# Layer 2's experts fed by a slot table and gathers; layer 3's key preparation placed in layer 2's router

## The diff under test

Layer 2 builds the slot table that layer 4 builds (`slot_table(1)`), POOL gathers 4 tiles for each of the 8 experts and writes 4 tiles for each in one queue, and the scatters, the slot loads and the clearing of the scatter table are gone. SP writes the normalised rows to HBM as a table before. PE prepares 12 of layer 3's 16 key heads ahead of the router's sums, then the last 4 heads and the values, then the products that place the slots. The null key of masked positions is added inside the key product, by a product of rank one, and the clearing of the value blocks stands ahead of the router on DVE.

```diff
@@ sync, sparse_experts
                 if l == 1:
-                    sp.wait_ge(scattered, 16 * 2 * T)
-                    for k in range(2):
-                        expert_slots(l, k, k)
+                    for b in range(B):
+                        sp.wait_ge(f_xn, T * 1 + (b + 1) * TPB)
+                        sp.dma_start(slots[1][0:NTOK, :].rearrange("(t p) d -> p t d", p=P)[:, b * TPB:(b + 1) * TPB, :],
+                                     RW[:, 0, b * TPB:(b + 1) * TPB, :]).then_inc(x_table, 16)
@@ tensor, keys
                 if l == 2 and j == 0:
-                    pe.wait_ge(mask_made, 1)
-                mm(PS[:, j % 2, 0:B * NK], AW[0:CD, j * P:(j + 1) * P], (CTM if l == 2 else CT)[:, :], start=True, stop=True).then_inc(p_mm, 1)
+                    pe.wait_ge(mask_made, 2)
+                    pe.wait_ge(nk_row, 1)
+                op = mm(PS[:, j % 2, 0:B * NK], AW[0:CD, j * P:(j + 1) * P], (CTM if l == 2 else CT)[:, :], start=True, stop=(l != 2))
+                if l == 2:
+
+                    op = mm(PS[:, j % 2, 0:B * NK], NKROW[0:1, :], OFF[0:1, :, :].rearrange("p b k -> p (b k)"), start=False, stop=True)
+                op.then_inc(p_mm, 1)
@@ tensor, prep
                             if l == 2:
-                                between()
-                                fill(22, 2)
                                 pe.wait_ge(null_in, 1)
-                                pe.wait_ge(keys_shut, 1)
-                        if h == g // 4 and l < 2:
+                        if h == (3 * g // 4 if l == 2 else g // 4):
                             between()
@@ tensor, experts and order
-                if l == 1:
-                    pe.wait_ge(nearly_scattered, 1)
-                else:
-                    pe.wait_ge(slots_named, 1)
-                fill({1: 22, 3: 28}[l], 0)
+                pe.wait_ge(slots_named, r + 1)
+                fill({1: 4, 3: 28}[l], 0)
                 turn(0, 0)
...
                 if l == 1:
+                    place_slots(1)
                     fallback()
@@ gpsimd
+            def gather_and_write(l):
+
+                pool.wait_ge(slots_named, ROUND[l] + 1)
+                pool.wait_ge(x_table, 16 * B * (ROUND[l] + 1))
+                pool.wait_ge(slots_clear, 32)
+                gather(l, 0)
+                gather(l, 1)
                 for e in range(E):
                     k = e % 2
                     if e + 2 < E:
-                        gather(e + 2)
+                        gather(l, e + 2)
...
-            def scatter(l):
-
-                for b in range(B):
-                    pool.wait_ge(f_xn, T * l + (b + 1) * TPB)
-                    g.tensor_copy(RW[:, 1, b * TPB:(b + 1) * TPB, 0:D], RW[:, 0, b * TPB:(b + 1) * TPB, 0:D]).then_inc(rows_copied, 1)
...
-                if l == 1:
-                    scatter(l)
-                    write_outputs(l)
-                if l == 3:
-                    gather_and_write()
+                if l in (1, 3):
+                    gather_and_write(l)
@@ vector
                     places()
-                    slot_rows(1)
+                    slot_table(1)
...
-            def shut_keys():
-
-                dve.wait_ge(p_ev, PREP0[2] + CHUNKS[2])
-                v.tensor_copy(KV[:, :, B * NK:B * NK + 1], null_k.unsqueeze(1).to_broadcast([P, 8, 1])).then_inc(null_in, 1)
-                k_all = KV[:, :, 0:B * NK]
-                v.tensor_tensor(k_all, k_all, OFF[:, :, :].rearrange("p b k -> p (b k)").unsqueeze(1).to_broadcast([P, 8, B * NK]),
-                                ALU.add).then_inc(keys_shut, 1)
-                dve.wait_ge(vb_ready, BLOCKS0[2])
+            def clear_values():
+
+                dve.wait_ge(p_ev, PREP0[2])
                 v.memset(VB[:, :, :], 0.0).then_inc(vb_zero2, 1)
...
                 front(l, 1)
+                if l == 1:
+                    clear_values()
                 router(l)
                 if l == 1:
-                    shut_keys()
                     residual()
                     centre_output()
```

More of the change, by code:

```diff
@@ L141, in fused_decoder_kernel @@
         GID = sb("GID", [P, E * SLOT_TILES[3]], I32)
-        IX = sb("IX", [P, 2 * T], I32)
-        ID = sb("ID", [P, 2, SLOT_TILES[3]], I32)
         CT = sb("CT", [CD, B * NK])
@@ L182, in fused_decoder_kernel @@
         FILL = sb("FILL", [P, 512], BF16)
-        PACE = sb("PACE", [P, 1])
+        NKROW = sb("NKROW", [1, P])
         KIND = sb("KIND", [P, 2])
@@ L225, in fused_decoder_kernel @@
         kinds_made = sem("kinds_made")
-        keys_shut, less_ready = sem("keys_shut"), sem("less_ready")
+        less_ready = sem("less_ready")
+        nk_turned, nk_row = sem("nk_turned"), sem("nk_row")
         xn_ready, xt_ready, xtb_ready = sem("xn_ready"), sem("xt_ready"), sem("xtb_ready")
@@ L235, in fused_decoder_kernel @@
         wo_sum, wo_mean, wo_centred = sem("wo_sum"), sem("wo_mean"), sem("wo_centred")
-        zero_made, slots_clear, r_idx, scattered = sem("zero_made"), sem("slots_clear"), sem("r_idx"), sem("scattered")
-        ws_in, xs_in, y_out = ([sem(f"{n}{k}") for k in range(2)] for n in ("ws_in", "xs_in", "y_out"))
-        xs_blank, ids_set, ids_ready, rows_copied = sem("xs_blank"), sem("ids_set"), sem("ids_ready"), sem("rows_copied")
+        zero_made, slots_clear = sem("zero_made"), sem("slots_clear")
+        ws_in, y_out = ([sem(f"{n}{k}") for k in range(2)] for n in ("ws_in", "y_out"))
+        xs_blank, ids_set = sem("xs_blank"), sem("ids_set")
         xs_turned, xts_ready, y_made, ys_ready = sem("xs_turned"), sem("xts_ready"), sem("y_made"), sem("ys_ready")
@@ L242, in fused_decoder_kernel @@
         x_acc = sem("x_acc")
-        fill_made, nearly_scattered = sem("fill_made"), sem("nearly_scattered")
+        fill_made = sem("fill_made")
         coli_made, cols_made, x_table, low_ready, placed, slots_named = (
@@ L432, in _ @@
             for l in (1, 3):
-                n = SLOT_TILES[l]
-                if l == 1:
-                    sp.dma_start(slots[l].rearrange("(e p j) d -> p e (j d)", p=P, j=n),
-                                 XS[:, 0, 0:n, :].rearrange("p j d -> p (j d)").unsqueeze(1).to_broadcast([P, E, n * ROW])).then_inc(slots_clear, 16)
                 sp.dma_start(made[l].rearrange("(p n) d -> p n d", p=P),
@@ L447, in expert_weights @@
                 sp.dma_start(WS[:, k, 0:n], ew[l].rearrange("(e p) n -> p e n", p=P)[:, e, :]).then_inc(ws_in[k], 16)
[L449 to L452, removed]
             def sparse_experts(l):
@@ L479, in pair @@
                         e = e0 + k
[L480 to L483, removed]
                         if more:
@@ L608, in project_values @@
                     pe.wait_ge(const_in, 32)
+                    mm(PS[0:1, 2, 0:P], null_k, ident, start=True, stop=True).then_inc(nk_turned, 1)
                 if l == 1:
@@ L803, in router @@
                 if l == 3:
[L804 to L808, removed]
+                    place_slots(l)
                 if l == 2:
@@ L822, in router, with place_slots @@
                     op.then_inc(un_turned, 1)
+            def place_slots(l):
+                for i in range(NP):
+                    pe.wait_ge(low_ready, NP // TPB * ROUND[l] + i // TPB + 1)
+                    op = mm(PS[:, 2, 0:2 * E * NS], LOWS[:, i, :], PICKS[:, i, :, :, :].rearrange("p r e a -> p (r e a)"),
+                            start=(i == 0), stop=(i == NP - 1))
+                op.then_inc(placed, 1)
             def experts0():
@@ L956, in turn @@
                 def turn(e, k):
-                    n, rows_in = (16, xs_in) if l == 1 else (16 * NS, xg_in)
-                    pe.wait_ge(rows_in[k], n * ((e - k) // 2 + 1) if isinstance(e, int) else n // 2 * (e - k) + n)
+                    n, n1 = 16 * SLOT_TILES[l], 16 * SLOT_TILES[1] * E // 2 * r
+                    pe.wait_ge(xg_in[k], n1 + n * ((e - k) // 2 + 1) if isinstance(e, int) else n1 + n // 2 * (e - k) + n)
                     wait(pe, xts_ready, E * r + e)
@@ L1214, in front @@
                 if l == 0:
-                    act.wait_ge(slots_clear, 48)
+                    act.wait_ge(slots_clear, 32)
                 if l == 3:
@@ L1488, in scale_down, with gather @@
                 g.tensor_tensor(w, w, WC[:, :].unsqueeze(2).to_broadcast([P, 4, P]), ALU.mult).then_inc(down_scaled, 1)
-            def gather(e):
+            def gather(l, e):
                 k = e % 2
                 if e >= 2:
-                    pool.wait_ge(xs_turned, E + e - 1)
-                for j in range(NS):
+                    pool.wait_ge(xs_turned, E * ROUND[l] + e - 1)
+                for j in range(SLOT_TILES[l]):
                     i = e * NS + j
-                    g.indirect_dma_start(XS[:, k, j, :], None, slots[3][0:NTOK, :], bass.IndirectOffsetOnAxis(ap=GID[:, i:i + 1], axis=0),
+                    g.indirect_dma_start(XS[:, k, j, :], None, slots[l][0:NTOK, :], bass.IndirectOffsetOnAxis(ap=GID[:, i:i + 1], axis=0),
```

(48 more changed lines are left out.)

## What the kernel has to compute

```python
# layer 2, feed-forward: 2048 tokens, 8 experts, 2 chosen, 512 slots for each expert
probs = softmax(x @ Wr); w_topk, e_topk = top_k(probs, 2)
oh = one_hot(e_topk.reshape(-1), 8)
pos = take_along_axis(cumsum(oh, axis=0) - 1, e_flat)      # place within the expert
keep = pos < 512
buf = zeros((8, 512, 128)).at[e_flat, pos].set(x_rep, mode='drop')
h = rms(buf, norm_w)
buf_out = (gelu(h @ Wg) * (h @ Wu)) @ Wd + buf
combined = x + sum(w_topk * buf_out[e_flat, pos] * keep)
fout = gelu(fh @ fWg) * (fh @ fWu) @ fWd + x               # fallback
out = where(a token has overflowed, fout, combined)
# layer 3, attention: a null key and value ahead of 77 keys, a key mask
k = concat([null_k, context @ Wk]); v = concat([null_v, context @ Wv])
sim = where(mask, (q * s) @ (k * s).T, -max); out = softmax(sim) @ v
```

## Where the time went without the edit

| quantity | before |
|---|---|
| time, median of 3 runs | 943.34 us (942.36 to 943.76) |
| profiled execution, its own time | 940.32 us |
| its span | 938.5 us |
| busy, share of span | PE 88%, PE loads 69%, DVE 62%, POOL 45%, ACT 43% |
| share of the chain that ended last | PE 55%, issue 13%, DVE 13%, POOL 9%, ACT 6%, DMA 4% |
| layer 2's router on DVE, first operation to the counts | 336.58 to 343.1 us |
| 32 scatters on POOL, first start to last landing | 351.56 to 396.38 us |
| layer 3's key heads, ACT's copies of heads 1 to 15 | start 357.26 to 372.39 us, 1.08 us a head |
| layer 3's 8 value chunks on PE | 372.55 to about 379.4 us |
| residual scaling and centring on DVE | 359.14 to 366.24 us |
| layer 2's experts on PE | 399.11 to 448.46 us |
| one expert on PE, transposes of expert 6 to those of expert 7 | 434.05 to 440.14 us |
| layer 3's value projection on PE | 448.57 to 462.99 us |

### One profiled run, no edit

The page is one execution under the profiler, slowest core; times in us unless marked ns, Lnnn a source line. Parts: engine busy times, 40 slices in busy tenths (PEclk is TensorE's granted clock), DMA queues, the critical chain, the costliest instruction groups (busy, mean ns, idle before and its releaser), DMA issues.

```text
span 938.5 us, 15863 instructions
## 1 busy us (share of the span) xinstructions
PE 828.4 (88%) x5155; PEld 645.6 (69%) x5155; DVE 577.9 (62%) x1348; ACT 407.3 (43%) x943; POOL 421.6 (45%) x400
## 2 busy tenths in 40 slices
PE   8999999999879867899799997899899984799990
PEld 4778886888757643456757776578577762499990
DVE  2298885455548865222399996444489877355544
ACT  6655556222255514334646654322466640234430
POOL 1444444355313517636545565400444440667751
PEclk9999999999999985999999999999999996799996
DMA  9800000766040001134500000000200023321115
GB/s 312 281 1 0 0 1 3 273 216 233 1 168 1 1 1 44 51 97 142 163 20 0 0 1 1 1 1 0 102 1 1 1 44 103 38 33 30 45 35 146
DMA packets 35659, 60.81 MB, mean 65 GB/s; under 512 B 4194, under 2 KB 25220, under 8 KB 33554
## 3 DMA queue, kind: packets, MB, share of 16 engines
q1 hardware_dynamic: 30994, 52.03, 16.7%
q0 software_dynamic: 4608, 8.02, 3.7%
HBM read 46.12 MB, written 15.38 MB: 66 GB/s over the span
## 4 chain that ended last, share of the span: by engine, by line
PE 55%; issue 13%; DVE 13%; POOL 9%; ACT 6%; DMA 4%; POOLq 0%; DVEq 0%; SPq 0%; ACTq 0%
PE PS L714 8%; PE PS L999 5%; PE PS L683 4%; PE PS L634 3%; POOL slots L1531 3%; PE PS L862 3%; PE PS L692 3%; POOL PR L1415 3%; PE PS L547 2%; PE PS L982 2%; PE PS L934 2%; PE PS L983 2%; PE PS L984 2%; DVE X L2077 2%; PE PS L988 2%
## 5 line engine op out<-in xcount | busy, mean ns | idle before, releaser
L1415 POOL TENSOR_TENSOR PR<-PR,RI 128x616 f32<-128x616 f32 (+1 forms) x112 | 136.8, 1222 | 198.8 <-DVE RI L1697 198.8
L714 PE MATMUL PS<-VW,PT 128*128 128x128 f32 (+5 forms) x1120 | 151.4, 282 | 16.9 <-ACT PT L1155 8.2
L714 PEld LDWEIGHTS PS<-VW,PT 128*128 128x128 f32 (+2 forms) x1120 | 133.8, 191 | 38.1 <-issue 12.1
L1155 ACT ACTIVATE PT<-PS 128x512 f32<-128x512 f32 x112 | 66.8, 596 | 125.0 <-PE PS L697 125.0
L1669 DVE TENSOR_REDUCE MX<-PS 128x8 f32<-128x616 f32 (+1 forms) x112 | 88.8, 793 | 47.5 <-PE PS L683 39.7
L683 PE MATMUL PS<-G,XTB 128*128 (+3 forms) x320 | 100.8, 438 | 1.5 <-DVE PR L1680 1.4
L2055 DVE TENSOR_TENSOR HS<-PS,GS 128x384 f32<-128x384 f32 (+2 forms) x80 | 42.4, 530 | 86.7 <-ACT GS L1296 86.5
L1686 DVE TENSOR_REDUCE RS<-PR 128x8 f32<-128x616 f32 (+1 forms) x112 | 88.7, 792 | 10.0 <-ACT PR L1169 6.3
L1169 ACT ACTIVATE PR<-PR 128x616 f32<-128x616 f32 (+1 forms) x112 | 81.1, 724 | 29.7 <-DVE PR L1680 23.3
L683 PEld LDWEIGHTS PS<-G,XTB 128*128 128x128 f32 x320 | 56.0, 195 | 42.8 <-issue 41.4
L547 PE MATMUL PS<-FILL 128*128 128x512 bf16 x227 | 63.9, 429 | 8.7 <-DVE X L2077 4.4
(11 more groups left out here) (266 smaller groups left out, 1760.1 us busy)
## 6 DMA issues: line engine op xcount, KB each, us to landing
VW<-slots SPq DMA_DIRECT2D x8, 1024.0 KB, 6.4
made<-XS SPq DMA_DIRECT2D x2, 2048.0 KB, 20.2
AW<-in_aw SPq DMA_DIRECT2D x2, 2048.0 KB, 8.4
AW<-slots SPq DMA_DIRECT2D x4, 1024.0 KB, 5.1
RW<-made SPq DMA_DIRECT2D x16, 256.0 KB, 4.8
WS<-in_ew SPq DMA_DIRECT2D x8, 384.0 KB, 3.3
WK<-in_ew SPq DMA_DIRECT2D x3, 768.0 KB, 5.8
WG<-in_ew SPq DMA_DIRECT2D x3, 768.0 KB, 10.8
```

Source lines behind the costliest of these rows:

```text
L714: op = mm(acc, PT[0:m, c, :], VW[0:m, batch_of(t), hf * 5 + c, :], start=(hf == 0 and c == 0), stop=end)
L1155: A(PT[:, 0:4, :], PS[:, 4, :].rearrange("p (c n) -> p c n", n=P), ACT.Copy).then_inc(pte_ready, 1)
L1415: g.tensor_tensor(p, p, RI[:, q, :].unsqueeze(2).to_broadcast([P, 8, KEYS[l]]), ALU.mult).then_inc(prob_ready, 1)
```

## Forecast, written ahead of the run

POOL's queue of 64 gathers and writes was to bound layer 2: experts start 12.8 us earlier, yet the last write ends 10 us later; with about 1 us of small terms, +11 us gives 954.3 us, range 948.0 to 960.0.

## Measured

The kernel now needs 2.2% more time.

| | before | after |
|---|---|---|
| time, median | 942.85 us (939.62 to 943.76, 4 runs) | 963.41 us (960.49 to 970.11, 4 runs) |
| ratio to before, 95% interval | | 1.0217 (1.0185 to 1.0248) |
| profiled execution, its own time; span | 940.32; 938.5 us | 963.59; 961.8 us |
| mean granted clock of PE | 0.952 | 0.936 |

The timeline of the changed kernel, at the places of the earlier trace rows (start us, duration us, engine, line, operation; in brackets the idle time before it and what ended it). The "sums" are the router's running sums, which DVE reads from PE; "named" slots are slots whose row numbers are ready.

The account below looks back on a forecast made before the run.

Parts of the forecast that it names:

- That POOL would be the limit: Layer 2's experts: 64 indirect DMAs at about 1.3 us; an expert costs POOL 10.4 us against 6.1 on PE.
- the gathers' idle stretches would not be closed: Layer 2's POOL idles before first transposes and first output; rival: gaps close, kernel takes 937 us (faster: chance 0.07).
- The tail of the stage: Layer 2's end: last two experts' outputs 7 and 11.5 us after the last gather (448.5), last write near 466.
- rank-one products and the early clearing, about 1 us more: Small terms: null-key products inside the key products and clearing of value blocks before the router add about 1 us.
- the 12 key heads ahead of the sums would cost the router about 7 us: Layer 2's router: its sums wait for 12 key heads, so DVE reads them near 351.3 instead of 344.6.

## Afterwards

### Why the prediction was wrong: right about the queue, blind to the clock

Forecast were 954.3 us (948.0 to 960.0) and slower; measured were 963.4 and slower. The time lies 3.4 us above the range.

**The main cause of the outcome.** The last write of layer 2 ends 21.5 us later (477.34 against 455.81), and nearly the whole loss stands there. 16.3 of it is that the router's sums come late (360.84 against 344.55), because the preparation of layer 3's keys now stands ahead of them: the stretch of key products and attention projections on PE takes 9.35 us longer, at a clock that fell, and the way from the last projection to the sums 7.8 us longer, less 0.8 us by which the stretch begins earlier. The other 5.2 us come from the exchange of scatters for gathers. It saves 20.9 us between the sums and the experts' first transposes (33.7 against 54.6) and then costs 26.1 in the experts' stage (82.8 against 56.7), because gathers and output writes share POOL's one queue at 1.3 us a call.

Runs show both parts. The key part alone in the kernel before, with scatters kept, made 954.6 us of 942.8: 11.7 us. Table and gathers on top of it made 963.4: 8.8 us more. Half of the layer's output writes left out of the changed kernel brought the stage to 65.7 us and the kernel to 948.7. Table and gathers without the key part were not run, so what they are worth when the sums come early is not shown.

**That POOL would be the limit: right.** It was argued that one expert would cost POOL 10.4 us against 6.1 on PE; the trace shows 10.48, in an unbroken line of calls from 405 to 462 us. Leaving out two of the eight calls an expert took that to 7.90. The Trainium skill, page "DMA: Bandwidth & Descriptors", section "SWDGE vs HWDGE vs iDMA", says that a GpSimd core builds the descriptors of such a DMA in software; the 1.0 us busy and 0.3 us between that POOL shows for 128 rows agree with a cost per call on POOL's side, not on the DMA engines', whose share was 0.25 to 0.37 between 410 and 460 us.

**That the gathers' idle stretches would not be closed: right.** Between the first eight gathers and the first transposes POOL idled 8.61 us (forecast 9), and 4.39 us for the first output (forecast 4).

**The tail of the stage: 3 us too short.** The outputs of the last two experts were put 7 and 11.5 us behind the last gather. The first of those writes started 10.1 us behind it (467.35 against 457.25). The rows took 2.87 us to reach PE, and PE, which now idled between experts, had a clock of 0.83 over 460 to 470 us where the experts before had 1.00. What each of the two is worth in these 3 us was not separated.

**The step that failed: "rank-one products and the early clearing, about 1 us more".** The forecast gave no working for that term. Eight products with one row of the array in use, each behind a product of 96 rows, cost far more. Even at full clock a pair took 1.43 us, and 1.04 with 128 rows in use. Then the clock fell from its upper level (2.4 GHz) to 0.50 (1.2 GHz), at about 324 us, while PE was busy 5.00 of 5 us by the profile, and it stayed there until about 340 us. The remaining pairs took 2.64 us instead of 1.43, and the last attention projection came 20.35 us behind the first key product instead of 11.0. The router's sums were therefore read at 360.84 (forecast 351.3), the fallback's first product came at 385.04 (forecast 376.3) and the experts' transposes at 394.54 (forecast 386.3).

Two runs show it. Without the products of rank one the kernel took 954.5 us (950.4 to 959.1). With the very same products spread over 128 rows, 127 of them zero, it took 954.6 us (952.0 to 959.6); the clock stayed at 1.00 from 320 to 335 us, and the stretch took 11.65 us. So the price of this small term was about 9 us, and it is what put the time outside the range. Of the 8.7 us between the two stretches about 3 are the slower pairs (an estimate, eight times the 0.39 us between 1.43 and 1.04), and the rest is the half clock. The runs do not separate whether the clock fell for the single row or for the gaps that it left: the weight loads stood idle 0.42 us at each change between the two kinds of product.

With 128 rows the last write ended at 465.19, where the forecast had 466. That agreement is in part luck: the experts began 3.6 us earlier than forecast (382.71 against 386.3), and their stage was 2.8 us longer (82.5 against 79.7).

The Trainium skill, page "TensorE: Matmul & The Clock Gate", section "Part 1: The HAM clock gate", says that the clock is set by how busy PE has been recently, and calls its full state the busy one. This case's trace differs, as far as the profile's busy time can say it: PE was busy 5.00 of 5 us and the clock fell. The measurement decides.

**That the 12 key heads ahead of the sums would cost the router about 7 us: right, within about 1 us.** With the products on 128 rows the sums are read 24.0 us behind the last attention projection (324.99 to 349.01), before 16.9 us (327.70 to 344.55). About 1.1 us of these 7.1 is the early clearing of the value blocks on DVE: the router's first operation there starts 1.1 us behind PE's last product for it (334.84 against 333.73), before at once. Six are the heads. The key part is no free half of the change either. Put alone into the kernel before, the sums came 15.7 us later: 5.9 in the key stretch, 11.7 between the last projection and the sums, where the clock was at 0.50 to 0.60 from 335 to 345 us, less 1.8 by which the stretch began earlier.

### What to carry to other kernels

When indirect DMAs move from a phase of their own into a loop, count the calls per round on the engine that issues them, and compare with the compute of a round; a phase of some 45 us in front of the loop can be cheaper than as many calls inside it, where the rounds become longer than the compute. An addition by a product of one row is not priced by its columns alone: look at the weight loads and the granted clock behind it. In this kernel the same product over all rows, with zero weights, took 8.8 us less. When a preparation is moved ahead of a short serial step, the wait of that step for it belongs in the sum. And when a change has two parts, run each alone: here the part that looked like a rearrangement cost at least as much as the other.

### What the runs showed of the hardware that was not expected

- PE's granted clock fell from 1.00 to 0.50 with PE busy without a gap by the profile, when products with one row in use alternated with products of 96 rows. It did not fall over 320 to 335 us with 128 rows in use, the same columns and the same zeros.
- At full clock, too, a pair of such products took 1.43 us with one row and 1.04 us with 128 rows, and the 96-row product within the pair was faster as well (0.52 us from start to start, against 0.71). With one row the weight loads were idle 0.42 us at each change, with 128 rows they ran ahead of the products.
- Executions of one kernel differed by several microseconds: the change took 960.49 to 970.11 us in four, with mean clocks of 0.940 and 0.926 at the two ends, and the kernel before 940.03 to 948.08 us in nine. Why the clock differed from run to run stays open, and so do the last 1.6 us of the 23.3 between the two spans, which arise behind layer 2.
